# Eight layer norms in four groups of tiles, their second half on ScalarE, their reciprocal root on Pool

**Profiler page.** How to read it: one execution, slowest core, us unless ns; L and a number is a source line. 1 busy time by engine, 2 the same in 40 slices (tenths; PEclk the granted TensorE clock), 3 DMA queues, 4 the chain that set the end, 5 groups by cost and what they waited for, 6 DMA issues and landing times.

```text
span 1110.7 us, 15723 instructions
## 1 busy us (share of the span) xinstructions
PE 915.0 (82%) x4930; PEld 711.2 (64%) x4930; DVE 825.6 (74%) x1479; ACT 501.6 (45%) x798; POOL 188.8 (17%) x169
## 2 busy tenths in 40 slices
PE   5795999978956988785979999999769989666568
PEld 3795777747953544443547777777449989633347
DVE  4897898956668766857366999999675789888541
ACT  1553688825526344421004888888426400243220
POOL 0001023100002644421020111130001000036500
PEclk9898899988978778866987999999889999779767
DMA  4583132100000000001001111210000000220001
GB/s 135 189 292 100 62 124 94 48 1 0 0 1 0 1 0 0 0 1 38 1 0 42 58 57 64 106 57 12 1 1 0 0 1 0 66 83 0 1 1 38
DMA packets 23059, 46.49 MB, mean 42 GB/s; under 512 B 5264, under 2 KB 17056, under 8 KB 18912
## 3 DMA queue, kind: packets, MB, share of 16 engines
q1 hardware_dynamic: 23024, 46.06, 12.1%
HBM read 44.87 MB, written 1.18 MB: 41 GB/s over the span
## 4 chain that ended last, share of the span: by engine, by line
PE 64%; DVE 22%; issue 7%; ACT 4%; DMA 1%; POOL 1%; DVEq 0%; ACTq 0%; SPq 0%; POOLq 0%
PE ps L370 21%; PE ps L624 15%; PE ps L1297 4%; DVE h_parts L791 3%; PE ps L291 3%; DVE big L801 2%; PE ps L325 2%; DVE stats L265 2%; PE ps L1497 1%; DVE big L1177 1%; PE ps L985 1%; PE ps L916 1%; PE ps L329 1%; PE ps L1289 1%; PE ps L980 1%
## 5 line engine op out<-in xcount | busy, mean ns | idle before, releaser
L370 PE MATMUL ps<-G,big 128*128 x2048 | 235.0, 279 | 4.2 <-DVE big L491 3.4
L370 PEld LDWEIGHTS ps<-G,big 128*128 128x128 f32 x2048 | 234.3, 195 | 6.1 <-issue 6.1
L624 PE MATMUL ps<-hT_parts,w_parts 128*128 128x512 f32 x576 | 166.8, 401 | 4.3 <-POOL w_parts L823 3.3
L624 PE MATMUL ps<-h_parts,w_parts 128*128 128x512 f32 x576 | 164.0, 395 | 6.3 <-DVE h_parts L791 6.0
L801 DVE TENSOR_TENSOR big<-big 128x512 f32<-128x512 f32 x192 | 140.7, 736 | 11.9 <-ACT big L712 9.5
L791 DVE TENSOR_TENSOR h_parts<-big,h_parts 128x512 fp32r<-128x512 f32 x192 | 147.2, 767 | 1.2
L491 DVE SCALAR_TENSOR_TENSOR big<-big,adjT 128x2048 f32<-128x2048 f32 x48 | 109.9, 2292 | 46.2 <-PE ps L370 38.7
L712 ACT ACTIVATE big<-ps,b_T 128x512 f32<-128x512 f32 x192 | 131.1, 686 | 18.8 <-PE ps L624 15.8
L705 ACT CAST h_parts<-big 128x512 fp32r<-128x512 f32 x192 | 118.4, 616 | 34.6 <-DVE big L801 33.9
L624 PEld LDWEIGHTS ps<-hT_parts,w_parts 128*128 128x128 f32 x576 | 110.8, 194 | 31.8 <-ACT big L712 4.4
L624 PEld LDWEIGHTS ps<-h_parts,w_parts 128*128 128x128 f32 x576 | 107.2, 188 | 35.9 <-DVE h_parts L791 12.0
(11 more groups left out here) (306 smaller groups left out, 1298.1 us busy)
## 6 DMA issues: line engine op xcount, KB each, us to landing
big<-in_adjT SPq DMA_DIRECT2D x16, 1024.0 KB, 4.8
big<-comb_L SPq DMA_DIRECT2D x14, 1024.0 KB, 4.8
expert_in<-in_L_ffn_W SPq DMA_DIRECT2D x16, 256.0 KB, 5.1
adjT<-in_L_hyinT SPq DMA_DIRECT2D x1, 2336.0 KB, 10.1
expert_in<-in_L_ffn_W SPq DMA_DIRECT2D x16, 128.0 KB, 4.4
adjT<-in_L_hyoutT SPq DMA_DIRECT2D x1, 1024.0 KB, 5.0
out<-x SPq DMA_DIRECT2D x4, 256.0 KB, 2.3
expert_in<-in_L_wx SPq DMA_DIRECT2D x1, 256.0 KB, 3.3
```

Of the source, the lines that this page charges most:

```text
L370: mm = pe.matmul(ps[:, i // TPB, (i % TPB) * VC:(i % TPB + 1) * VC], PR[:, b, i * P:(i + 1) * P], G[:, sign, bass.ds(jj * 2 + b, 1), :], s ...
L624: mm = pe.matmul(out, w[p], xs[q], start=flags["first"] and step == 0, stop=flags["first"] and step == 2, skip_group_check=not flags["first"])
```

**Timings so far.**

| what | value |
|---|---|
| time, median of 3 runs | 1115.27 us (1113.12 to 1124.46) |
| span of the profiled execution | 1110.7 us |
| PE busy | 915.0 us, 82% |
| DVE busy | 825.6 us, 74% |
| ACT busy | 501.6 us, 45% |
| POOL busy | 188.8 us, 17% |
| chain that ended last, by engine | PE 64%, DVE 22%, issue 7%, ACT 4%, DMA 1%, POOL 1% |
| in that chain: PE L291 (the transposes of the norm) | 3% |
| in that chain: DVE L265 (the statistics of the norm) | 2% |
| L275 DVE, normalisation of one tile | 112 in seven norms, median 339 ns, and 16 in the eighth, 341 ns |
| L280 ACT, square root of all variances | 8, mean 217 ns, and 6 table loads of 1283 ns |

**Computes.**

```python
...
    x = x + _L0_gnn_ref(_layernorm(x, axis=-1), adj, L0_gnn_W, L0_gnn_a)
    x = x + _L0_ffn_ref(_layernorm(x, axis=-1)[None], L0_ffn_Wg, ...)[0]
    x = x + _L1_gnn_ref(_layernorm(x, axis=-1), adj, L1_gnn_W, L1_gnn_a)
    x = x + _L1_ffn_ref(_layernorm(x, axis=-1)[None], L1_ffn_W_in, ...)[0]
    x = x + _L2_gnn_ref(_layernorm(x, axis=-1), adj, L2_gnn_weight, L2_gnn_bias)
    x = x + _L2_ffn_ref(_layernorm(x, axis=-1)[None], L2_ffn_Wg, ...)[0]
    x = x + _L3_gnn_ref(_layernorm(x, axis=-1), adj, L3_gnn_W, L3_gnn_a, L3_gnn_wtrans)
    x = x + _L3_ffn_ref(_layernorm(x, axis=-1)[None], L3_ffn_W_fx, ...)[0]
    return x
```

**Modification.**

- Each norm is done in four groups of four tiles: statistics and aggregates of group c+1, then the normalisation of group c.
- Pool adds EPS to the variances of a group and raises them to the power -0.5; the square root on ScalarE and the reciprocal on VectorE go.
- VectorE forms -mean * rstd of a group (`shift`) and normalises two of its four tiles; ScalarE normalises the other two as an affine activation.
- x is loaded in four pieces with a semaphore each, and each group waits for its own updates of x.
- In the first norm the setup copies (`gat_setup_vector`) come before all statistics; they came behind the aggregates.
- Some semaphores are shared between distant uses, with their counts shifted.

The diff, cut to its core:

```diff
@@ -56,7 +56,12 @@
             return ctx.enter_context(nc.sbuf_tensor(name, shape, dt))
 
         sems = {}
-        reused = {}
+        reused = {"stored": ("x_in0", 16), "comb_out": ("x_in1", 16), "comb8": ("x_in2", 16), "comb_b1": ("x_in3", 16),
+                  "m_expA": ("score_vec", 3), "m_proj": ("zeros", 1),
+                  "m_rms": ("power", 1)}
+
+        def later(name, count):
+            return reused[name][1] + count
 
         def S(name):
             name = reused.get(name, (name,))[0]
@@ -76,6 +81,8 @@
         mean_var = sb("mean_var", [P, NT, 2])
         std = sb("std", [P, NT])
         rstd = sb("rstd", [P, NT])
+        shift = sb("shift", [P, NT])
+        power = sb("power", [P, 4])
 
         gat_wT = sb("gat_wT", [P, 3, D])
         gat_a = sb("gat_a", [P, 3, 2])
@@ -259,36 +266,85 @@
         def norm_rows(n):
             return h_all if n == 7 else h_rows
 
-        def norm_vector(dve, n, need):
-            dve.wait_ge(S("x_updates"), need)
-            for i in range(NT):
+        def norm_ready(dve, n, c):
+
+            if n == 0:
+                dve.wait_ge(S(f"x_in{c}"), 16)
+                return
+            before = STAGES[n - 1]
+            updates = {"gnn3": [4, 4, 5, 6], "gnn0": [1, 1, 2, 3], "gnn1": [1, 1, 2, 3], "mamba": [4, 8, 12, 16],
+                       "sage": [4, 8, 12, 16]}.get(before, [1, 2, 3, 4])
+            dve.wait_ge(S("x_updates"), need[before] + updates[c])
+
+        def norm_stats(dve, n, c):
+            norm_ready(dve, n, c)
+            for i in range(4 * c, 4 * c + 4):
                 dve.bn_stats(stats[:, i, :], x[:, i, :]).then_inc(S("stats"), 1)
-            for i in range(NT):
+            for i in range(4 * c, 4 * c + 4):
                 dve.wait_ge(S("stats"), NT * n + i + 1)
                 dve.bn_aggr(mean_var[:, i, :], stats[:, i, :]).then_inc(S("mean_var"), 1)
+
+        def norm_rstd(dve, n, c):
+            tiles = slice(4 * c, 4 * c + 4)
+            dve.wait_ge(S("rstd"), NG * n + c + 1)
+            dve.scalar_tensor_tensor(shift[:, tiles], mean_var[:, tiles, 0], -1.0, rstd[:, tiles],
+                                     ALU.mult, ALU.mult).then_inc(S("shift"), 1)
+
+        def norm_pool(pool, n):
+            if n == 0:
+                pool.memset(power[:, :], -0.5).then_inc(S("power"), 1)
+                pool.wait_ge(S("power"), 1)
+            for c in range(NG):
+                tiles = slice(4 * c, 4 * c + 4)
+                pool.wait_ge(S("mean_var"), NT * n + 4 * (c + 1))
+                pool.tensor_scalar(std[:, tiles], mean_var[:, tiles, 1], EPS, None, ALU.add).then_inc(S("std"), 1)
+                pool.wait_ge(S("std"), NG * n + c + 1)
+                pool.tensor_tensor(rstd[:, tiles], std[:, tiles], power[:, :], ALU.pow).then_inc(S("rstd"), 1)
+
+        def norm_half(dve, n, c):
+            norm_rstd(dve, n, c)
+            for i in range(4 * c, 4 * c + 2):
+                dve.tensor_scalar(norm_rows(n)[:, i, :], x[:, i, :], mean_var[:, i, 0:1], rstd[:, i:i + 1],
+                                  ALU.subtract, ALU.mult).then_inc(S("h_rows"), 1)
+
+        def norm_vector(dve, n):
             if n == 0:
                 gat_setup_vector(dve)
-            dve.wait_ge(S("std"), n + 1)
-            dve.reciprocal(rstd[:, :], std[:, :]).then_inc(S("rstd"), 1)
-            dve.wait_ge(S("rstd"), n + 1)
-            for i in range(NT):
-                dve.tensor_scalar(norm_rows(n)[:, i, :], x[:, i, :], mean_var[:, i, 0:1], rstd[:, i:i + 1],
-                                  ALU.subtract, ALU.mult).then_inc(S("h_rows"), 1)
+            norm_stats(dve, n, 0)
+            for c in range(1, NG):
+                norm_stats(dve, n, c)
+                norm_half(dve, n, c - 1)
+            norm_half(dve, n, NG - 1)
+
+        def norm_other_half(act, n, c):
+            act.wait_ge(S("shift"), NG * n + c + 1)
+            for i in range(4 * c + 2, 4 * c + 4):
+                act.activation(norm_rows(n)[:, i, :], x[:, i, :], ACT.Identity, bias=shift[:, i:i + 1],
+                               scale=rstd[:, i:i + 1]).then_inc(S("h_rows_act"), 1)
+
+        def norm_turned(act, n, c):
+            act.wait_ge(S("h_turned"), NT * n + 4 * (c + 1))
+            act.copy(hT[:, c * 512:(c + 1) * 512], ps[:, 6 + c % 2, :]).then_inc(S("hT"), 1)
 
         def norm_scalar(act, n):
-            act.wait_ge(S("mean_var"), NT * (n + 1))
-            act.activation(std[:, :], mean_var[:, :, 1], ACT.Sqrt, bias=EPS).then_inc(S("std"), 1)
-            for g in range(NG):
-                act.wait_ge(S("h_turned"), NT * n + 4 * (g + 1))
-                act.copy(hT[:, g * 512:(g + 1) * 512], ps[:, 6 + g % 2, :]).then_inc(S("hT"), 1)
+            for c in range(1, NG):
+                norm_other_half(act, n, c - 1)
+                if c >= 2:
+                    norm_turned(act, n, c - 2)
+            norm_other_half(act, n, NG - 1)
+            norm_turned(act, n, NG - 2)
+            norm_turned(act, n, NG - 1)
 
         def norm_tensor(pe, n):
-            for g in range(NG):
-                if g >= 2:
-                    pe.wait_ge(S("hT"), NG * n + g - 1)
+            for c in range(NG):
+                if c >= 2:
+                    pe.wait_ge(S("hT"), NG * n + c - 1)
                 for i in range(4):
-                    pe.wait_ge(S("h_rows"), NT * n + 4 * g + i + 1)
-                    pe.transpose(ps[:, 6 + g % 2, i * P:(i + 1) * P], norm_rows(n)[:, 4 * g + i, :], ident[:, :])\
+                    if i < 2:
+                        pe.wait_ge(S("h_rows"), 8 * n + 2 * c + i + 1)
+                    else:
+                        pe.wait_ge(S("h_rows_act"), 8 * n + 2 * c + i - 1)
+                    pe.transpose(ps[:, 6 + c % 2, i * P:(i + 1) * P], norm_rows(n)[:, 4 * c + i, :], ident[:, :])\
                         .then_inc(S("h_turned"), 1)
 
         def hT_ready(eng, n, c=NG - 1):
...
@@ -1514,7 +1570,8 @@
                 act.copy(s_h[:, i % 4, :], h_all[:, bass.ds(g * 4 + i, 1), :]).then_inc(S("s_staged"), 1)
 
             hT_ready(act, n)
-            act.wait_ge(S("h_rows"), NT * (n + 1))
+            act.wait_ge(S("h_rows"), 8 * (n + 1))
+            act.wait_ge(S("h_rows_act"), 8 * (n + 1))
             for i in range(4):
                 stage(0, i, True)
 
...
@@ -1775,7 +1832,7 @@
         NORMS = {"gnn0": 0, "moe0": 1, "gnn1": 2, "mamba": 3, "sage": 4, "moe2": 5, "gnn3": 6, "slice": 7}
         UPDATES = {"gnn0": 3, "moe0": 4, "gnn1": 3, "mamba": NT, "sage": NT, "moe2": 4, "gnn3": 6, "slice": 4}
         need = {}
-        total = 16
+        total = 0
         for s in STAGES:
             need[s] = total
             if s == "gnn3":
@@ -1794,6 +1851,7 @@
             for name, n in CREDITS.items():
                 pool.sem_inc(S(name), n)
             for s in STAGES:
+                norm_pool(pool, NORMS[s])
                 if s == "gnn3":
                     gat_pool(pool)
                 if s[:3] == "moe":
@@ -1808,7 +1866,9 @@
 
         @block.sync
         def _(sp):
-            sp.dma_start(x[:, :, :], t["x"].rearrange("(i p) d -> p i d", p=P)).then_inc(S("x_updates"), 16)
+            x_in = t["x"].rearrange("(i p) d -> p i d", p=P)
+            for c in range(NG):
+                sp.dma_start(x[:, 4 * c:4 * c + 4, :], x_in[:, 4 * c:4 * c + 4, :]).then_inc(S(f"x_in{c}"), 16)
             sp.dma_start(ident[:, :], t["ident"]).then_inc(S("gat_loaded"), 16)
             for l, L in enumerate(("L0", "L1", "L3")):
                 sp.dma_start(gat_wT[:, l, :], t[f"{L}_gnn_WT"]).then_inc(S("gat_loaded"), 16)
@@ -1854,12 +1914,12 @@
                 tiles = slice(c * NT // parts, (c + 1) * NT // parts)
                 sp.dma_start(outs[0].rearrange("(i p) d -> p i d", p=P)[:, tiles, :], x[:, tiles, :])\
                     .then_inc(S("stored"), 16)
-            sp.wait_ge(S("stored"), 16 * parts)
+            sp.wait_ge(S("stored"), later("stored", 16 * parts))
 
         @block.vector
         def _(dve):
             for s in STAGES:
-                norm_vector(dve, NORMS[s], need[s])
+                norm_vector(dve, NORMS[s])
                 if s[:3] == "gnn":
                     gat_vector(dve, "L" + s[3], NORMS[s])
                 if s[:3] == "moe":
```

More of the change, by code:

```diff
@@ L679, in moe_tensor @@
                 if (s, k) == (1, HC[L] - 1):
-                    pe.wait_ge(S("comb8"), 16 * (m + 1))
+                    pe.wait_ge(S("comb8"), later("comb8", 16 * (m + 1)))
                     pe.matmul(ps[:, c, :], b2[:, m, :], comb8[:, c * 512:(c + 1) * 512], start=False, stop=False,
@@ L798, in moe_vector @@
                     if (c, k) == (0, 0):
-                        dve.wait_ge(S(f"comb_b{s}"), jj * 16 + 16 * ((3 + s) * m + 1))
+                        dve.wait_ge(S(f"comb_b{s}"), jj * 16 + 16 * ((3 + s) * m + 2))
                     dve.wait_ge(S("act_h"), at + 1 + RING)
@@ L856, in moe_sync @@
```

(10 more changed lines are left out.)

**Outcome.** New time over old: 1.0068, so slower.

The changed kernel takes 1121.16 us (median of 20 runs, 1116.04 to 1129.46), the kernel before 1113.76 us (20 runs beside them, 1110.56 to 1124.46). The ratio is 1.0068, 95% interval 1.0048 to 1.0088: 7.4 us slower by the medians.

What follows compares the result with a forecast made beforehand. The prediction took VectorE to bound the norms. Six norms gaining 7.5 us in all, the last nothing, and the first losing 2.8 us summed to -4.7 us: 1110.5 us, with a range of 1103 to 1117 us.

Steps and rivals of the forecast that it cites:

- this loss: First norm: setup copies ahead of all statistics make the transposes end at 21.0 instead of 18.2 us, 2.8 us lost.
- the arrival of x in four pieces: First norm: statistics start only behind the setup copies, so the earlier arrival of x in pieces is unused; no gain.
- the gain of each norm: From first statistics to last transpose: 8.3 us instead of 9.55, 1.25 us gained in six norms, 7.5 us in all.
- VectorE's own work: Second graph stage's norm: statistics 3.19, aggregates 1.15, half the normalisation 2.1, four shifts at 0.2 us each: 7.2 us.
- The wait for Pool: Each norm's last group: two small Pool operations with their handovers may expose 0.5 us, judged from a 217 ns copy.
- TensorE's tail behind VectorE: End of each norm: the last four transposes, two of them behind ScalarE, add 0.6 us.
- Pool's slack: Expert stages: Pool's weight splits start later but have slack; no loss was counted for them.
- the root's table loads: ScalarE in the norms: the root's table loads go, but lay in its idle time; no gain was counted.
- The strongest way to the other side: Pool's power over 1.5 us, weight DMAs 2 us later: no norm gains, the first loses 5 us, kernel takes 1120 us.

**Why the prediction was wrong.**

The prediction said 1110.5 us (1103 to 1117), a gain of 4.7 us. The kernel became 7.4 us slower, 1121.16 us.

**The main cause is the first norm.** The change puts the setup copies of the attention weights, which wait for matmuls, ahead of all statistics. VectorE then stands idle until these matmuls are done, the first statistics start at 12.42 us instead of 7.26, and the transposes end at 21.68 instead of 18.21, with the whole kernel behind them. With that order alone put back, the changed kernel took 1114.23 us, ratio 1.0008 to the kernel before (1.0068 with it). That order alone, in the kernel before, cost 3.9 us (1118.30 us against 1114.42). So it is about half of the 7.4 us by the second of these runs, and more by the first, whose interval of 0.9979 to 1.0037 leaves 4.1 us for the rest. The prediction saw this loss and put it at 2.8 us; 3.47 us were measured, since the norm itself came out longer than it assumed. The forecast that the arrival of x in four pieces would go unused there held, and with the old order the pieces are of use: statistics then start at 3.58 us and the transposes end at 17.34.

**The step that failed first is the gain of each norm, forecast as 1.25 us in six norms, 7.5 us in all.** The prediction took the norms to run with nothing beside them. Four norms gained 0.38 us each (9.17 us from first statistics to last transpose, against 9.55 in the second graph stage), the second expert stage's gained 1.26 us (before, Pool's splits ran beside it and stretched its 16 normalisations to 6.40 us), while the first expert stage's lost 0.20 us and the last one 0.66 us: 1.9 us in all. Even this did not reach the ends of the stages. The six stages behind the first expert stage took 880.9 to 882.9 us together in the five traces with shared norms and Pool's power, and 881.1 to 882.6 us in the three traces with all norms in the old form. The terms of the norm in the second graph stage were these:

- VectorE's own work: forecast 7.2 us, measured 6.84 (from 243.50 to 251.70 without its two waits of 0.43 and 0.93).
- The wait for Pool: forecast 0.5 us for the last group alone, measured 1.36: 0.93 in the last group and 0.43 in the first. It was taken from a 217 ns copy; a power of four elements per partition takes 1.04 us, and the addition ahead of it another 0.23 to 0.30.
- TensorE's tail behind VectorE: forecast 0.6 us, measured 0.97, as ScalarE ends its two tiles after VectorE.

With the power replaced by a root on ScalarE and a reciprocal on VectorE this norm took 8.79 us, and the kernel 1122.00 us. So the missing gain of the norm is partly Pool's power, but the loss is not.

**The step that was missing is TensorE's clock in the first expert stage.** The prediction priced everything behind the norms as unchanged. The 32 gate matmuls there took 3.72 us before and 6.83 us after, at a granted clock of 0.96 and 0.50, which is 3.1 us with no instruction changed. This can't be put down to the gaps between the groups: with that norm in its old form, transposes in one piece, the gates still took 6.83 us. In the kernel before with only its setup copies moved they took 3.74. Over all nine traces the gates of this stage took 3.72 to 3.83 us in the three kernels with every norm in the old form and 6.37 to 6.83 us in the six others, while those of the second expert stage took 6.83 or 6.84 us in all nine. In the three the granted clock rose from 0.5 to full within 0.2 us of the end of 4.3 us of transposes in one piece (at 114.8 us before the change). With the same transposes in the otherwise changed kernel it stayed at 0.5 for 12 us longer, with TensorE at work. What decides the clock there is not settled, and no run shows whether the gates are slow in the shortest runs of the changed kernel too. The Trainium skill, "TensorE: Matmul & The Clock Gate", section "What's actually happening", says that the point at which a kernel's clock rises depends on the phase of a free-running monitor and so varies between runs; the two traces with the same transposes and different gates (6.83 and 3.74 us) agree with that, and no run here isolates it. That all nine traces divide by the form of the norms may be chance or an effect of the code ahead of the gates.

**Pool's slack was right at the start of the expert stages, and not the whole story in the loop.** Pool cuts each expert weight into two parts, and these splits now queue behind its part of the norm. They began at 116.30 us instead of 105.53 and held nothing back: they were done by 121.8 us, and the first expert matmul waited for the gates until 125.1. Beside them VectorE's last two normalisations took 1.00 us instead of 0.60. In the loop TensorE waited 8.8 us on Pool's splits in the trace after and 3.3 us before, but also 8.8 us in the kernel before with its setup copies moved, so the sharing of the norms is not needed for it. With the weight DMAs issued earlier in both kernels those waits were equal, 3.4 us, and the kernels still lay 6.0 us apart. The forecast that the root's table loads lay in ScalarE's idle time held: all eight roots of the kernel before ended a wait for VectorE's aggregates, 109.8 us in all.

The sum, from the rows of the two traces: 3.5 (first stage) + 3.3 (first expert stage up to its loop, 3.1 of it the gates) + 7.1 (its loop) - 0.2 (the six other stages) = 13.7 us. Without the loop it is 6.6 us, and the medians are 7.4 apart. The loop took 98.7 to 106.6 us in traces of kernels with the old norms and 99.8 to 108.1 us with the shared ones; that its waits fall on the changed kernel more often is not shown. Nor is the 3.1 us of the gates shown in the medians by a run that changes them alone.

The strongest way to the other side, as it was put, needed a power of over 1.5 us and weight DMAs 2 us later. The power took 1.04 us and the DMAs came 0.2 us earlier; the time went past 1120 us for the reasons above.

**What to carry to other kernels.**

When work on an in-order engine is put into pieces, look at what the new order puts in front of the first piece: one wait for a DMA and a matmul, moved ahead of work that could have covered it, cost 3.9 us by itself, more than all norms together gave back. Check too whether a gain at the end of a norm is still there at the end of its stage: here some 2 us in six norms left 0.2 us. Price a small operation from a row of the same function on the same engine; a copy of 217 ns said nothing about a power of 1.04 us. And a change of a few microseconds in a kernel whose TensorE clock rises and falls should be judged by many runs, and by traces in which the clock of the stages behind is read too.

**What the runs showed of the hardware.**

- A Pool cast of 128x256 took 0.40 us with VectorE idle or in statistics, 0.86 us where it met two of VectorE's two-input operations, and up to 4.30 to 4.53 us where those ran without a pause: it then lay across seven or eight of them, not one. The Trainium skill, "SBUF — State Buffer", section "Who interferes with whom", says that a VectorE instruction with two SBUF inputs contends with a Pool instruction that reads SBUF, and that the shared port pair is an exclusive lock. The trace agrees, and the cast's wait is longer than any single VectorE operation beside it (0.69 us for most).
- A Pool power (`pow`) of 128x4 took 1.04 to 1.06 us in all 32 of the changed kernel; a square root of the same shape on ScalarE took 0.20 us.
- The times of one kernel scatter by several us. With the weight DMAs issued earlier the kernel before ran from 1110.59 to 1113.72 us, without it from 1110.22 to 1120.31 us on the same chip; the changed kernel with the earlier DMAs still ran from 1113.88 to 1122.33 us.
- The same 32 gate matmuls of the first expert stage took 3.7 to 3.8 us in three traces and 6.4 to 6.8 us in six, with the granted clock at full or at half for most of them.
